# The scan's square of y on ScalarE, and the older groups' sum one token earlier

### What is the reference?

```python
def _L3_xattn_ref(X, W_init):
    lr = 1.0 / X.shape[-1]

    def step(W, x_t):
        pre = jnp.einsum('boi,bi->bo', W, x_t)
        y_t = jax.nn.sigmoid(pre)
        dW = jnp.einsum('bo,bi->boi', y_t, x_t) - (y_t ** 2)[..., None] * W
        W_new = W + lr * dW
        return (W_new, y_t)
    _, m_traj = lax.scan(step, W_init, jnp.swapaxes(X, 0, 1))
    return jnp.swapaxes(m_traj, 0, 1)
...
    x = x + jnp.tanh(g_xattn[3]) * _L3_xattn_ref(_layernorm(x, axis=-1), ctx_1024)
```

### What was edited?

The square of y, scaled by 1/16 before it is squared (so that the factor is lr = 1/256), is now made by ScalarE between the two sigmoids of a token, into squared_y, and signalled by square_ready. VectorE's decay computes (1 - squared_y) times the source in place of (nq + 1) times it. VectorE's products no longer stand behind a square on the same engine; they wait for y themselves. The far product and its sum into the next group's columns stand at the end of the second token (i == 1) in place of inside the third, which now runs as the other tokens do; the sum is added to v in place. Each token's first decay waits for the last sum of the token before.

```diff
--- before.py
+++ after.py
@@ -2938,11 +2938,13 @@
     SENT = NG - 2
     FRONT = NG // 2 + 1
     PASSES, BEGIN = 28, 20
+    ROOT_LR = 1.0 / 16
+    assert ROOT_LR * ROOT_LR == LR
     QUARTER = (0, 1, 0, 1, 2, 3, 0, 1, 0, 1, 2, 3, 0, 1, 2, 3)
     with ExitStack() as ctx:
         st = Stage(nc, ctx, "ss")
         v = st.sb("v", [P, C, S])
-        nq = st.sb("nq", [P, 2, C])
+        squared_y = st.sb("squared_y", [P, 2, C])
         adds = st.sb("adds", [P, 2, C, 2 * TG])
         left = st.sb("left", [P, 2, C, 2 * TG])
         far = st.sb("far", [P, C, TG])
@@ -2964,7 +2966,7 @@
         gm_in = [st.sem(f"gm_in{n}") for n in range(NBLK)]
         v_ready, y_ready, yz_ready, z_ready = (st.sem(n) for n in ("v_ready", "y_ready", "yz_ready", "z_ready"))
         z_ps, zT_ready, acc_ready = (st.sem(n) for n in ("z_ps", "zT_ready", "acc_ready"))
-        own = st.sem("own")
+        own, square_ready = st.sem("own"), st.sem("square_ready")
         block = ctx.enter_context(nc.Block())
 
         def by_batch(ap):
@@ -3020,6 +3022,10 @@
                 m, i = divmod(t, TG)
                 act.wait_ge(v_ready, t + 1)
                 nc.scalar.activation(y_all[:, :, :, t], by_batch(v[:, :, t]), ACT.Sigmoid).then_inc(y_ready, 1)
+                if t < S - 1:
+                    act.wait_ge(y_ready, t + 1)
+                    nc.scalar.activation(by_batch(squared_y[:, t % 2, :]), y_all[:, :, :, t], ACT.Square, scale=ROOT_LR
+                                         ).then_inc(square_ready, 1)
                 if m < SENT:
                     if i == 0 and m >= 2:
                         act.wait_ge(z_ready, m - 1)
@@ -3054,45 +3060,27 @@
             def decayed(out, t, src, n):
 
                 return nc.vector.scalar_tensor_tensor(
-                    out, nq[:, t % 2, :].unsqueeze(2).broadcast_to([P, C, n]), 1.0, src, ALU.add, ALU.mult)
-
-            nq_done, summed = {}, [0]
-
-            def square(t):
-
-                yt = y_all[:, :, :, t]
-                dve.wait_ge(y_ready, t + 1)
-                nq_done[t] = step(nc.vector.scalar_tensor_tensor(by_batch(nq[:, t % 2, :]), yt, -LR, yt,
-                                                                 ALU.mult, ALU.mult))
-
-            def join_older(t, m, add, lft, left_done, first, old):
-
-                cols = slice(t + 1 + first, t + 1 + old)
+                    out, squared_y[:, t % 2, :].unsqueeze(2).broadcast_to([P, C, n]), 1.0, src, ALU.subtract, ALU.mult,
+                    reverse0=True)
+
+            summed = [0]
+
+            def join_older(m, a_done):
+
+                ahead = slice(TG * (m + 1), TG * (m + 2))
                 c0 = (m + 1) % PER * TG
                 if m == 0:
                     past = p0[:, :, :, TG:2 * TG]
                 else:
                     past = acc[(m + 1) // PER % 2][:, :, 0:P].rearrange("p h (b t) -> p h b t", b=B)[
                         :, :, :, c0:c0 + TG]
-                rest_done = step(decayed(lft[:, :, first:old], t, v[:, :, cols], old - first))
-                dve.wait_ge(own, left_done)
-                nc.vector.tensor_tensor(v[:, :, t + 1:t + 1 + first], add[:, :, 0:first], lft[:, :, 0:first], ALU.add
-                                        ).then_inc(v_ready, 1)
-                n = 3 if m < SENT else 1
-                if n > 1:
-                    dve.wait_ge(yz_ready, t)
-                a_done = step(decayed(az[:, m % 2, :, 0:n], t, az[:, m % 2, :, 0:n], n))
-                dve.wait_ge(own, rest_done)
-                step(nc.vector.tensor_tensor(lft[:, :, first:old], lft[:, :, first:old], add[:, :, first:old], ALU.add))
-                if m > 0:
                     dve.wait_ge(acc_ready, m)
                 dve.wait_ge(own, a_done)
                 far_done = step(nc.vector.tensor_tensor(by_batch(far[:, :, :]), past,
                                                         by_batch(az[:, m % 2, :, 0:1]).broadcast_to([P, KD, B, TG]),
                                                         ALU.mult))
-                square(t + 1)
                 dve.wait_ge(own, far_done)
-                summed[0] = step(nc.vector.tensor_tensor(v[:, :, cols], lft[:, :, first:old], far[:, :, :], ALU.add))
+                summed[0] = step(nc.vector.tensor_tensor(v[:, :, ahead], v[:, :, ahead], far[:, :, :], ALU.add))
 
             def token(t):
                 m, i = divmod(t, TG)
@@ -3101,12 +3089,12 @@
                 old = behind if i == 0 else reach
                 first = old if i == TG - 1 else 1
                 add, lft = adds[:, t % 2, :, :], left[:, t % 2, :, :]
+                dve.wait_ge(y_ready, t + 1)
                 step(product(add[:, :, 0:old], t, i + 1, i + 1 + old))
-                dve.wait_ge(own, max(nq_done[t], summed[0]))
+                dve.wait_ge(square_ready, t + 1)
+                if summed[0]:
+                    dve.wait_ge(own, summed[0])
                 left_done = step(decayed(lft[:, :, 0:first], t, v[:, :, t + 1:t + 1 + first], first))
-                if i == 2 and m < NG - 1:
-                    join_older(t, m, add, lft, left_done, first, old)
-                    return
                 if m < NG - 1:
                     if i == 0:
                         a_done = step(decayed(az[:, m % 2, :, 0:1], t, az[:, 1 - m % 2, :, 0:1], 1))
@@ -3136,13 +3124,13 @@
                                             ).then_inc(z_ready, 1)
                 if old > first:
                     dve.wait_ge(own, left_done)
-                    step(nc.vector.tensor_tensor(v[:, :, cols], add[:, :, first:old], lft[:, :, first:old], ALU.add))
-                if t + 1 < S - 1:
-                    square(t + 1)
+                    summed[0] = step(nc.vector.tensor_tensor(v[:, :, cols], add[:, :, first:old], lft[:, :, first:old],
+                                                             ALU.add))
+                if i == 1 and m < NG - 1:
+                    join_older(m, a_done)
 
             step(nc.vector.memset(az[:, 1, :, 0:1], 1.0))
             nc.vector.tensor_copy(by_batch(v[:, :, 0:TG]), p0[:, :, :, 0:TG]).then_inc(v_ready, 1)
-            square(0)
             for t in range(S - 1):
                 if t % TB == 0:
                     k = t // TB
```

### What does the profiler show before the change?

How to read it: one execution, slowest core, us unless ns; L and a number is a source line. 1 busy time by engine, 2 the same in 40 slices (tenths; PEclk the granted TensorE clock), 3 DMA queues, 4 the chain that set the end, 5 groups by cost and what they waited for, 6 DMA issues and landing times. The chain is left out here.

```text
span 1986.9 us, 39008 instructions
## 1 busy us (share of the span) xinstructions
PE 1834.9 (92%) x13655; PEld 1503.8 (76%) x13656; DVE 1274.7 (64%) x4643; ACT 820.8 (41%) x2233; POOL 278.0 (14%) x514
## 2 busy tenths in 40 slices
PE   8899998999998999999999998997982989999987
PEld 6567765777777998999999997775542877778854
DVE  7868876888885461221221255676797539999988
ACT  3433334666663111111111112774586434445568
POOL 2001112000001250000000054331000320001022
PEclk9999998999999999999999998998996989999999
DMA  6211112121112812223322122111000031111100
GB/s 234 91 56 43 48 48 85 44 85 44 44 44 62 286 56 82 88 87 89 89 85 89 26 59 59 46 47 53 13 0 0 1 108 36 37 39 40 25 12 32
DMA packets 142595, 124.98 MB, mean 63 GB/s; under 512 B 76896, under 2 KB 121704, under 8 KB 140648
## 3 DMA queue, kind: packets, MB, share of 16 engines
q1 hardware_dynamic: 131576, 107.65, 17.1%
q0 software_dynamic: 3072, 8.39, 1.3%
q10 hardware_dynamic: 7792, 6.95, 1.0%
HBM read 86.39 MB, written 36.63 MB: 62 GB/s over the span
## 5 line engine op out<-in xcount | busy, mean ns | idle before, releaser
L1785 ACT ACTIVATE me_sg<-me_ps_g 128x512 f32<-128x512 f32 x106 | 63.3, 597 | 484.5 <-PE me_ps_g L1650 484.5
L1825 DVE TENSOR_TENSOR me_h<-me_sg,me_ps_u 128x512 f32<-128x512 f32 x106 | 72.8, 687 | 272.9 <-PE me_ps_u L1650 272.8
L1293 ACT ACTIVATE ca_e<-ca_scored,ca_neg_max 128x256 f32<-128x256 f32 x256 | 126.5, 496 | 71.6 <-DVE ca_neg_max L1357 71.6
L1650 PE MATMUL me_ps_g<-me_x_turned,me_w 128*128 128x128 f32 x1184 | 144.7, 276 | 2.7 <-DVE me_x_turned L1845 2.7
L1650 PEld LDWEIGHTS me_ps_g<-me_x_turned,me_w 128*128 128x128 f32 x1184 | 140.6, 192 | 6.0 <-issue 4.4
L1650 PE MATMUL me_ps_u<-me_x_turned,me_w 128*128 128x128 f32 x1184 | 144.3, 275 | 0.0
L1650 PEld LDWEIGHTS me_ps_u<-me_x_turned,me_w 128*128 128x128 f32 x1184 | 138.2, 192 | 0.0
L1658 PE MATMUL me_ps_y<-me_w,me_h 128*128 128x256 f32 x592 | 133.9, 379 | 0.0
L3022 ACT ACTIVATE sc_y_all<-ss_v 128x16 f32<-128x16 f32 x256 | 60.9, 238 | 143.1 <-DVE ss_v L3119 100.9
L1658 PEld LDWEIGHTS me_ps_y<-me_w,me_h 128*128 128x128 f32 x592 | 109.7, 190 | 13.3
L1357 DVE CUSTOM_DVE_ANT_0 ca_scored<-ca_main,ca_mask_add 128x256 f32<-128x256 f32 x256 | 91.4, 421 | 21.7 <-PE ca_main L1236 21.6
(11 more groups left out here) (464 smaller groups left out, 4339.4 us busy)
## 6 DMA issues: line engine op xcount, KB each, us to landing
me_w<-in_L_ffn_w_e SPq DMA_DIRECT2D x24, 1024.0 KB, 8.2
ca_k_list<-kv_out SPq DMA_DIRECT2D x28, 256.0 KB, 2.3
ca_v_list<-kv_out SPq DMA_DIRECT2D x28, 256.0 KB, 2.3
sk_gb<-scan_g_band SPq DMA_DIRECT2D x14, 512.0 KB, 3.7
moe_x_list<-me_zeros SPq DMA_DIRECT2D x1, 5248.0 KB, 21.0
me_x_tile<-moe_x_list SPq DMA_DIRECT2D x152, 32.0 KB, 2.2
moe_y_list<-me_y ACTq DMA_DIRECT2D x37, 128.0 KB, 1.7
ca_kT<-ca_k_list SPq DMA_DIRECT2D x4, 1024.0 KB, 5.1
```

Of the source, the lines that this page charges most:

```text
L1293: nc.scalar.activation(e[:, g % 4, e_, it, :], scored[:, g % 2, e_, it, :], ACT.Exp, scale=-1.0, bias=neg_max[:, g % 2, n:n + 1], accum_ou ...
L1650: last = nc.tensor.matmul(ps[:, j * P:(j + 1) * P], w[:, n, kt, f:f + P], x[:, kt, :], start=(kt == 0), stop=(kt == KD - 1))
L1785: nc.scalar.activation(sg[:, c, :], ps_g[c][:, :], ACT.Silu).then_inc(done, 1)
L1825: nc.vector.tensor_tensor(h[:, c, :, :].rearrange("p j n -> p (j n)"), sg[:, c, :], ps_u[c][:, :], ALU.mult).then_inc(done[c], 1)
```

### What were the times without the change?

| | |
|---|---|
| median of 3 runs | 1989.94 us (1989.52 to 1990.51) |
| the profiled execution | 1988.63 us, its span 1986.9 us |
| whole span: PE, DVE, ACT busy | 92%, 64%, 41% |
| scan, 1626 to 1899 us of the span (273.0 us): PE, DVE, ACT busy | 253.74, 264.90, 124.69 us |
| ACT y from v, in the scan, 255 times | 60.6 us busy, 238 ns each, 142.4 us idle before, until DVE's add of v |
| DVE square of y into nq, 255 times | 47.9 us busy, 188 ns each, 3.6 us idle before |
| DVE far from acc, 62 times | 13.9 us busy, 225 ns each, 1.2 us idle before |
| table loads of ScalarE in the scan | one, at 1624.52 us, ahead of the first token |

### What did the forecast say?

The prediction took the scan's token chain, with VectorE nearly always busy in a 4.24 us group, as the bound. Per group +0.27 +0.14 -0.18, some +0.23 us, over 62 groups +14 us, gave 2004 us, range 1995 to 2012.

### Did it help?

The kernel now needs 2.5% more time.

The changed kernel takes 2039.45 us (2037.9 to 2041.67, 4 runs) against 1990.22 us before (1989.52 to 1990.51): the ratio is 1.025, with a 95% interval of 1.0238 to 1.0262. It is 49 us slower. The forecast had the direction, but 2004 us and a range up to 2012 us.

The account below looks back on a forecast made before the run.

Parts of the forecast that it names:

- the two right places: In the scan: the square, moved within the same token chain, and the join, far and its sum now ahead of the third decay.
- the wait for TensorE's products: In each group's join: zT stands behind the square, some 0.14 us later, and far waits as long for PE's products.
- The square moves and gains nothing: In the short tokens: y, hand-overs, square, decay and add make some 0.77 us against 0.76 before, so nothing is won.
- The fourth token gains 0.18 us: In each group's fourth token: y to its own add falls from 0.99 to some 0.81 us, giving back 0.18 us.
- The in-order path of far, its sum and the decay: At the join: far and its sum ahead of the third decay lose 0.27 us per group; without PE's wait +6 us overall.
- The other side, a faster kernel at 1979 us: In the scan: VectorE overlaps far and both sums, the third add stays, 11 us less; chance of faster by over 0.2% 0.10.

### Why the direction was right and the size was not

The forecast was 2004 us, 14 us slower, and the changed kernel took 2039.45 us against 1990.22, 49 us slower. It named the two right places, but took one term, the wait for TensorE's products, several times too small: 8 us in all, where 40.9 us hung on it.

- **The main cause.** The sum of the older groups now stands ahead of the third token's decay, and far, the product that scales TensorE's acc for it, asks for acc before acc is ready. The changed kernel's profile shows VectorE idle ahead of far 62 times, once in each group that reads acc, 39.5 us in sum, and names PE's ss_acc as what it waited for. With far made from another, always ready tile in place of acc, which leaves the older groups out, the kernel took 1998.52 us: 40.9 of the 49 us are gone. Before the change the same request came 0.65 us later than acc was ready, behind the third token's add, while ScalarE made the fourth y; that slack hid TensorE's whole path.

- **The square moves and gains nothing: right.** The forecast said that a short token's loop would stay near 0.77 us from y to the add of v, since a hand-over and a square of 0.23 us on ScalarE replace the square on VectorE. In the changed kernel it is 0.76 us (1728.11 to 1728.87), as before. With the square alone moved to ScalarE the kernel took 1993.73 us, ratio 1.0017 (1.0007 to 1.0026), so 2.9 us slower. VectorE's busy time in the scan was no guide: the moved instruction stayed in the same loop. ScalarE begins the square 0.27 us after y, once y is done, while the independent sigmoid into az began 0.13 us after y before. The Trainium skill's page "ScalarE: Activation LUTs", section "What ACT_TABLE_LOAD costs", says that back-to-back activations overlap by some 93 ns. The trace agrees for the independent pair (0.24 us long, the next 0.13 us later, an overlap of 0.11 us) and shows that the dependent square has no such overlap. The same section has a table load at about 1283 ns; the trace shows 1283 ns, and both kernels have one load only in the scan, ahead of its first token, so the squares brought no load.

- **The fourth token gains 0.18 us: right.** Freed of the older groups' work it takes 1.03 us from the third add to its own in place of 1.21 us.

- **The in-order path of far, its sum and the decay, +0.27 us ahead of the third add, net +6 us over the scan: right but for 0.04 us.** Without the wait for TensorE, the step from the second to the third add was 1.34 in place of 1.03 us, so +0.31 us, and the whole kernel was 7.7 us slower (1998.52 against 1990.86).

- **The wait for TensorE, +0.14 us in a group or 8 us in all: the term that failed.** In a steady group far started 0.53 us later than VectorE's order allows (1729.93 for 1729.40), and 40.9 us hung on it in all. Three parts were missing.
  - TensorE makes acc from zT, ScalarE's copy of the turned z. The forecast let these products end some 0.5 us after zT ends, at about 1744.90 in its group, just when far could ask. But where VectorE was really released, it was 0.74 us after the start of TensorE's matmuls for acc (1729.19 to 1729.93), and these start 0.05 us after zT ends: 0.79 us after zT. In the forecast's group they start at 1744.41, so acc would be ready at about 1745.15, by this estimate 0.25 us later than it said. With only the sum of the older groups moved, and zT where it always was, far waited 0.17 us in about half of the steady groups, where the forecast's figures give none. The trace of the kernel before held the figure too, though not as a wait in its lists. In the eight groups in which TensorE first ran extra matmuls into ss_ps_f (the next stage's input), its matmuls for acc came late, and far started 0.66 to 0.75 us after them, as in the changed kernel:

```profile
...
1783.48 0.71 PE L3175 MATMUL ss_acc<-sk_gm,ss_zT 32*128 32x128 f32 x4
...
1784.22 0.23 DVE L3090 TENSOR_TENSOR ss_far<-ss_acc,ss_az 128x64 f32<-128x64 f32 x1
...
```

  - The forecast put zT 0.14 us later for the square ahead of it; it was 0.27 us (0.65 in place of 0.38 us after y), as the square must first wait for y to end. With the square back on VectorE and the older groups' sum left early the kernel took 2017.68 us, 21.8 us less than with both. So the square, which by itself costs 3 us, costs 22 us beside the early sum: it lies on the way from z to acc, and the fall of the clock from 1720 us on, told next, is part of these 22 us.
  - The longer group leaves TensorE idle for 0.64 us ahead of the turning of z in place of 0.26 us, and its granted clock falls to a mean of 0.83 from 1720 to 1800 us, where it was 1.00. With two more idle matmuls in each group the clock was 1.00 there and the kernel took 2033.14 us, 6.3 us less. Also, in the eight groups in which TensorE has the extra matmuls into ss_ps_f to run, far waits 0.75 to 0.98 us, and 1.8 us in two of them; before, the slack took most of that.

- **The other side, a faster kernel at 1979 us, did not come about.** It needed far and the sums hidden behind other work. Even with no wait for TensorE they added 0.31 us in the step, more than the 0.18 us that the fourth token gives back.

### What carries over to other kernels?

Moving a consumer one token earlier spends the slack of its producer, and a list of waits without it shows only that there was no wait, not how large the slack was: follow the producer's path from its own input (z, turn, copy, product) and count its end from a place where somebody really waited for it, not from the modelled end of a matmul. Here a few late groups of the kernel before were such a place. An instruction moved to an idle engine may still stand in the same loop, and also ahead of another instruction of that engine that a third engine waits for; here the two halves of the change cost 3 and 27 us by themselves and 49 us together. Where matmuls into an unused tile keep TensorE's clock up, their number has to follow the length of the loop.

### What did the runs show that was not expected?

The two halves do not add up: 2.9 us for the square alone and 26.8 us for the older groups' sum alone, but 49.2 us for both. Some 19 us come only from both together, as the square delays zT by 0.27 us in each group, which matters just where VectorE waits for acc, and as the clock fell to 0.83 from 1720 to 1800 us only with both in. With the sum alone moved it was 1.00 from 1680 to 1760 us and 0.96 from 1760 to 1800 us, but 0.87 from 1640 to 1680 us, where both together show 0.90 and the kernel before 0.98. How the 19 us divide between zT's place and the clock was not measured.

From the start of the first of the two matmuls into acc that far needs to the start of far, where far waited in a steady group, it takes 0.74 us when they have 128 columns, 0.69 us with 64 and 0.66 us with 32. Each matmul is shown as 0.27 us long, and the next starts some 0.15 us after it.
